# Order of VectorE's passes, halves of the attention output, and the engine of one byte plane in a fused transformer block

### Which function is being tuned?

```python
h = layernorm(x) * (1 + ca) + sa                  # modulation from c and wmod, per batch
q, v = h @ Wq.T, h @ Wv.T
state[t] = decay * state[t - 1] + v[t]            # one decay for each of 16 heads
y = layernorm(q * state) * gamma + beta
x = x + ga * ((y * silu(h @ Wg.T)) @ Wo.T)
m = layernorm(x) * (1 + cb) + sb
drive = relu(m @ W_fc.T) ** 2 @ W_proj.T          # 1024 hidden channels
x = x + gb * spikes(drive) / 5                    # spikes: 0 to 5, a step function of drive
```

### What does the change do?

In VectorE's slot, y times gate comes behind one threshold pass rather than two, and the scans come behind two rather than three; the third pass goes behind q times state. TensorE no longer waits for the whole scan of tile s+2 ahead of the attention output, but for scan half k ahead of output half k. The upper 16-bit plane of y is made by GpSimd, between its second and third low part; ScalarE makes the lower one alone.

```diff
--- before.py
+++ after.py
@@ -264,6 +264,12 @@
 
         def half(ap, k):
             return ap[:, k * T:(k + 1) * T]
+
+        def plane(j):
+            return planes[:, :, j, :].rearrange("q h (c p) -> q h c p", c=C)
+
+        def y_bits(j):
+            return y[:, :, :].bitcast(U16).rearrange("q h (p c j) -> q j h c p", c=C, j=2)[:, j, :, :, :]
 
         y_planes = nc.dram_tensor("y_planes", [2 * D, T], U16, kind="Internal").ap()
         stat_rows = {k: nc.dram_tensor(f"stat_rows_{k}", [2, T], F32, kind="Internal").ap() for k in "xym"}
@@ -408,9 +414,19 @@
                 nc.gpsimd.tensor_tensor(sq_lo[:, k, :], sq[:, k % SQ, :], sq_hi[:, k, :].bitcast(F32),
                                         ALU.subtract).then_inc(sq_lo_ready, 1)
 
+            def upper_plane(s):
+                wait(pool, planes_out, 16 * (s + A - FIRST["y"]))
+                wait(pool, y_ready, s + A + 1)
+                nc.gpsimd.tensor_copy(plane(1), y_bits(1)).then_inc(planes_ready, 1)
+
             def slot(s, p):
                 if live(s, 0):
-                    for k in range(4):
+                    for k in range(2):
+                        low(s, k)
+                if live(s, A) and not goes_back("y", s):
+                    upper_plane(s)
+                if live(s, 0):
+                    for k in range(2, 4):
                         low(s, k)
                 if live(s, B):
                     inverse_std("m", s + B)
@@ -542,11 +558,7 @@
                 n = s + A - FIRST["y"]
                 wait(act, planes_out, 16 * n)
                 wait(act, y_ready, s + A + 1)
-                for j in range(2):
-                    nc.scalar.activation(
-                        planes[:, :, j, :].rearrange("q h (c p) -> q h c p", c=C),
-                        y[:, :, :].bitcast(U16).rearrange("q h (p c j) -> q j h c p", c=C, j=2)[:, j, :, :, :],
-                        ACT.Copy).then_inc(planes_ready, 1)
+                nc.scalar.activation(plane(0), y_bits(0), ACT.Copy).then_inc(planes_ready, 1)
 
             def slot(s, p):
                 if ends(s):
@@ -841,14 +853,12 @@
                     spike_pass(s, 0)
                 if last_z:
                     z_low(s)
+                if live(s, B) and not last_z:
+                    gated(s)
                 if live(s, E):
                     spike_pass(s, 1)
-                if live(s, B) and not last_z:
-                    gated(s)
                 if starts(s):
                     stats_of("x", s - 1, 1)
-                if live(s, E):
-                    spike_pass(s, 2)
                 if live(s, A) and not starts(s):
                     scan(s, p, [0])
                 if live(s, B) and not last_z:
@@ -862,6 +872,7 @@
                     wait(dve, z_lo_ready, s + B + 1)
                     q_times_state(s, p)
                 if live(s, E):
+                    spike_pass(s, 2)
                     spike_pass(s, 3)
                 if live(s, B):
                     attn_residual(s, p)
@@ -1055,6 +1066,8 @@
                 wait(pe, z_hi_ready, s + B + 1)
                 parts = [(wo_hi[:, j, :], wo_lo[:, j, :], z_hi[:, j, :], z_lo[:, j, :]) for j in range(H)]
                 for k in range(H):
+                    if live(s, A) and not before(s):
+                        wait(pe, scanned, H * (s + A) + k + 1)
                     product(half(o_sums(s), k), parts, k * P,
                             (z_lo_ready, s + B + 1) if k == 0 else None).then_inc(attn_summed, 1)
 
@@ -1095,8 +1108,6 @@
                     wait(pe, gate_ready, s + A)
                     queries(s, p)
                 if live(s, B):
-                    if live(s, A):
-                        wait(pe, scanned, H * (s + A + 1))
                     if starts(s):
                         pe.wait_ge(y_ready, s + A + 1)
                     attn_out(s, p)
```

### What does the profiler show before the change?

The page is one execution under the profiler, slowest core; times in us unless marked ns, Lnnn a source line. Parts: engine busy times, 40 slices in busy tenths (PEclk is TensorE's granted clock), DMA queues, the critical chain, the costliest instruction groups (busy, mean ns, idle before and its releaser), DMA issues.

```text
span 663.0 us, 7281 instructions
## 1 busy us (share of the span) xinstructions
PE 602.3 (91%) x2560; PEld 483.2 (73%) x2560; DVE 517.8 (78%) x858; ACT 425.0 (64%) x572; POOL 271.3 (41%) x235
## 2 busy tenths in 40 slices
PE   5977998989899898989989898998989989899995
PEld 5864887868688786868868686786868868688874
DVE  4698679798887979788787988878888786956366
ACT  3435867668486766848577685666758567366751
POOL 1352544516344451724336163452724335143540
PEclk9999899989989998998989899798999979899999
DMA  8312443335444344444533355243544424020000
GB/s 347 117 76 95 100 141 111 104 142 133 131 108 140 104 107 148 126 130 109 146 90 102 127 129 158 65 116 138 128 128 110 143 66 127 0 65 1 32 33 32
DMA packets 58420, 73.00 MB, mean 110 GB/s; under 512 B 40464, under 2 KB 40464, under 8 KB 58128
## 3 DMA queue, kind: packets, MB, share of 16 engines
q1 hardware_dynamic: 58096, 71.75, 36.3%
q10 hardware_dynamic: 288, 0.79, 0.3%
HBM read 50.34 MB, written 15.37 MB: 99 GB/s over the span
## 4 chain that ended last, share of the span: by engine, by line
DVE 41%; PE 24%; DMA 13%; ACT 9%; POOL 6%; issue 2%; DVEq 0%; ACTq 0%
PE pair L984 10%; DMA rows_m<-stat_rows_m 10%; PE fc_ps L984 7%; DVE spikes L740 5%; PE drive L1026 5%; DVE state L748 5%; DVE m L704 4%; DVE m L711 4%; DVE z_lo L793 3%; DMA stat_rows_m<-moments_m 3%; POOL moments_m L402 3%; DVE y L789 3%; DVE spikes L737 2%; DVE m_lo L783 2%; DVE y L711 2%
## 5 line engine op out<-in xcount | busy, mean ns | idle before, releaser
L408 POOL TENSOR_TENSOR sq_lo<-hidden_f,sq_hi 128x512 fp32r<-128x512 f32 x126 | 175.6, 1397 | 300.3 <-ACT sq_hi L481 299.8
L471 ACT ACTIVATE hidden_f<-fc_ps 128x512 f32<-128x512 f32 x128 | 75.3, 589 | 51.5 <-PE fc_ps L984 51.1
L984 PE MATMUL fc_ps<-m_hi,fc_hi 128*128 128x512 f32 x256 | 104.1, 407 | 0.0
L1026 PE MATMUL drive<-sq_hi,proj_hi 128*128 128x512 f32 x256 | 101.8, 398 | 0.8 <-DVE x L757 0.8
L984 PE MATMUL fc_ps<-m_hi,fc_lo 128*128 128x512 f32 x256 | 101.9, 398 | 0.0
L1026 PE MATMUL drive<-sq_hi,proj_lo 128*128 128x512 f32 x256 | 101.6, 397 | 0.0
L1026 PE MATMUL drive<-sq_lo,proj_hi 128*128 128x512 f32 x256 | 101.6, 397 | 0.0
L481 ACT ACTIVATE sq_hi<-hidden_f 128x512 fp32r<-128x512 f32 x128 | 80.6, 630 | 3.7 <-DVE hidden_f L807 0.2
L984 PE MATMUL fc_ps<-m_lo,fc_hi 128*128 128x512 f32 x256 | 80.8, 397 | 0.0
L477 ACT ACTIVATE hidden_f<-hidden_f 128x512 f32<-128x512 f32 x124 | 78.3, 632 | 3.9
L546 ACT ACTIVATE by_token<-y 128x1024 uint16<-128x1024 uint16 x26 | 52.4, 2064 | 39.3 <-DVE y L777 39.3
(11 more groups left out here) (120 smaller groups left out, 1069.0 us busy)
## 6 DMA issues: line engine op xcount, KB each, us to landing
xt<-x_tok SPq DMA_DIRECT2D x16, 512.0 KB, 6.0
xc<-x_ch SPq DMA_DIRECT2D x16, 512.0 KB, 7.5
out_ch<-x SPq DMA_DIRECT2D x15, 512.0 KB, 4.1
h<-x_ch SPq DMA_DIRECT2D x14, 512.0 KB, 6.8
rows_x<-stat_rows_x SPq DMA_DIRECT2D x14, 512.0 KB, 5.0
rows_m<-stat_rows_m SPq DMA_DIRECT2D x14, 512.0 KB, 4.9
y_planes<-by_token SPq DMA_DIRECT2D x13, 512.0 KB, 2.8
rows_y<-stat_rows_y SPq DMA_DIRECT2D x13, 512.0 KB, 3.6
```

The lines of the kernel that those rows point to most:

```text
L408: nc.gpsimd.tensor_tensor(sq_lo[:, k, :], sq[:, k % SQ, :], sq_hi[:, k, :].bitcast(F32), ALU.subtract).then_inc(sq_lo_ready, 1)
L471: nc.scalar.activation(relu[:, k % RELU, :], half(fc_ps, k % 2), ACT.Relu).then_inc(relu_ready, 1)
L984: last = nc.tensor.matmul(out, w[:, columns:columns + P], x, start=i == 0, stop=i == n - 1)
L1026: last = nc.tensor.matmul(half(drive, j), w[:, k, j * P:(j + 1) * P], x[:, k, :], start=k == 0 and i == 0, stop=k == F - 1 and i == 2)
```

### How long did it take before?

| what | before |
|---|---|
| median of 2 runs | 669.37 us |
| the profiled execution, its own time | 664.74 us |
| its span | 663.0 us |
| mean granted TensorE clock | 0.962 |
| TensorE busy | 602.3 us (91%) |
| VectorE busy | 517.8 us (78%) |
| ScalarE busy | 425.0 us (64%) |
| GpSimd busy | 271.3 us (41%) |

### What was expected?

The prediction took VectorE's sequence in each tile slot, with the statistics' round trip through memory, to set the period. Saving 1.9 us a slot over 13 or 14 slots gave 25 us, so likeliest 643 us, range 628 to 658.

### What happened to the run time?

The changed kernel takes 625.8 us (median of 11 runs, 624.82 to 627.3). The kernel before, measured beside it, takes 665.95 us (median of 10 runs). The profiled execution has a span of 624.5 us, after 663.0 us.

A forecast was written before the change was run, and what follows sets the result against it.

The forecast's parts named there:

- the term on VectorE's chain: VectorE's waits at the attention residual (1.4 us) and for transposed x1 (0.43 us) go: 1.9 us a slot.
- gets to the hidden chunks earlier: ScalarE loses one copy of 2.06 us in each slot and reaches the hidden chunks earlier; no gain given.
- the earlier scans: VectorE's scans come one threshold pass, 1.22 us, earlier, so TensorE should be done before VectorE reaches the attention residual.
- that TensorE keeps part of its wait: Ahead of the attention output, TensorE keeps part of its 2.6 us wait if VectorE's sequence sets the period; no further gain.
- GpSimd's copy: Plane of 1024 columns on GpSimd, idle then: 2 to 3.5 us, its chunks and m's variance power hardly late.
- The feared slowdown of VectorE beside it: Rival: GpSimd's copy takes 5 us or more, slows VectorE's passes, delays chunks; about 690 us; slower had chance 0.05.

### Why was the prediction wrong?

The prediction was 643 us, with a range of 628 to 658 us; measured were 625.8 us. The direction was right, the size too small by 17 us. About 3 us of that is the base: it subtracted 25 us from 669 us, the median of two runs of the kernel before, which is 666 us over ten. That alone is more than the 2.2 us by which the time lies below the range. The rest is a gain of 40 us where 25 to 26 us were summed.

**The main cause.** The kernel is bound by a loop through VectorE, once in each slot (the stretch in which every engine works off its list once): threshold passes, scans, attention residual, statistics of m, their way through GpSimd and memory, and back. The change shortens that loop from 39.29 to 36.27 us a slot, 3.02 us on the mean of twelve slots, 39 us over the 13 slots. Of the 3.02 us, 2.03 us lie ahead of the statistics of m, because TensorE starts the attention output behind the first half of the scan and is done before VectorE comes to the residual. The other 1.0 us lies behind their start. GpSimd makes the low part of each chunk of the hidden channels by a subtraction. In the kernel before, that of chunk 3 ran beside VectorE's subtractions on h (the first step in normalising h of a later tile) and ahead of GpSimd's variance step (its first step on the variance of m); in two of the twelve slots chunk 2 met the first subtraction too. In the changed kernel the low part of chunk 3 is over before either. That makes the stretch from the statistics of m to its moments 0.61 us shorter, and the one from the moments to the variance step 0.39 us.

**Right: the term on VectorE's chain.** The prediction read 1.9 us a slot from three waits of VectorE for TensorE, 0.64, 0.80 and 0.43 us. Measured are 2.03 us. That a reading of one slot comes so close is partly luck, as the statistics start anywhere from 15.73 to 18.44 us in the twelve slots of the kernel before. With one part alone put into the old kernel, the wait by halves (scan half k ahead of output half k), the statistics start at 15.13 us into the slot instead of 17.17 us. They are enough for this term, but they are not its only source: in the changed kernel with the whole scan awaited again, the statistics start at 15.60 us on the mean, so 1.57 of the 2.03 us are there without them. It was also right that TensorE's own wait and its slow matmuls would add nothing to this term.

**Wrong: the sum ended at the statistics of m.** The prediction said that ScalarE "gets to the hidden chunks earlier", and gave this no price. Nor did it price what an earlier y does to the chunks. Together they are the missing third. ScalarE feeds GpSimd's chunks, and GpSimd's subtractions and VectorE's hold each other up: the first subtraction on h takes 0.69 us alone and took 1.83 us in six of twelve slots of the kernel before, where chunk 3 started with it. The trace of before had this pair of rows at one start time, 267.27 us. In the changed kernel chunk 3 starts 3.94 us earlier in the slot, the subtraction only 2.0 us; 1.95 us of that are lost again with both planes on ScalarE, and 1.26 us with VectorE's old order. With both 16-bit planes of y made by ScalarE again the changed kernel took 636.2 us instead of 625.8 us, although the statistics started no later; with chunk 3 then moved behind the variance step, at the same load of ScalarE, it took 628.2 us. So it is chiefly chunk 3's place, not ScalarE's time, that counts.

**Half right: the earlier scans.** The prediction took moving the passes as a help for TensorE. That holds where TensorE awaits the whole scan, as the 15.60 us show. With the halves awaited one by one it is not needed: with VectorE's old order put back into the changed kernel, that kernel took 633.8 us, but the statistics did not start later (15.13 us). There the order acts through the earlier y, the earlier planes, and again chunk 3, whose meeting with the subtraction returned (1.35 us).

**Right in kind: that TensorE keeps part of its wait.** Its wait for the scan fell from 37.1 to 5.7 us, and another 7.6 us now stand ahead of the transposing of x1, the sum of attention and residual. The granted clock rose from 0.962 to 0.995. In the kernel before, TensorE stood still for 3.06 us and then ran its next 3.1 us at 0.50, the lower of its two levels (1.2 of 2.4 GHz), with matmuls 0.43 us apart; in the changed kernel the pause is 0.46 us and the level stays at 1.00. The higher clock is not the gain by itself: with the waits by halves alone in the old kernel it was 0.995 as well, and the kernel took 648.1 us. The first matmul behind the pause, before and after:

```profile
257.42 0.79 PE L984 MATMUL pair<-z_hi,wo_hi 128*128 128x512 f32 x1 [3.06 <-DVE state L748]
```

```profile
248.56 0.50 PE L995 MATMUL pair<-z_hi,wo_hi 128*128 128x512 f32 x1 [0.46 <-DVE state L760]
```

The view of the kernel before by stretches (microseconds, then busy time of each engine, the granted clock in the third column from the end), ahead of the pause, behind it, and later, and then the changed kernel around its pause:

```profile
250.00:254.00 4.00, 4.00 (x19) 3.19 (x17) 4.00 (x4) 2.51 (x5) 0.18 (x1) 1.00 0.96 374
257.40:260.50 3.10, 3.08 (x7) 2.48 (x8) 2.36 (x3) 1.68 (x1) 0.00 (x0) 0.50 0.00 0
261.50:264.00 2.50, 2.50 (x13) 1.99 (x12) 1.92 (x3) 1.89 (x2) 0.00 (x0) 1.00 0.06 24
```

```profile
248.50:250.50 2.00, 1.94 (x8) 1.61 (x9) 1.87 (x3) 0.54 (x1) 0.50 (x1) 1.00 0.00 0
```

**Right: GpSimd's copy.** The estimate for the 16-bit plane that GpSimd took over was 2 to 3.5 us in idle time; measured are 2.05 us, and it delays neither chunk 2 nor chunk 3. The feared slowdown of VectorE beside it did not come: two threshold passes in a row beside the copy took 2.48 us together, and two in a row with GpSimd idle, in the kernel before, took 2.48 us too.

**The parts do not add up.** Undone one at a time from the changed kernel, the planes cost 10.4 us, the waits by halves 11.8 us and the order 8.0 us, 30.2 us together, where the whole is worth 40 us. The halves alone bring 20 us to the kernel before. Moving chunks 2 and 3 behind the variance step as well brings it to 636.1 us, not to 625.8 us. There the postponed work falls beside the subtractions on m (1334 ns each, 1121 ns in the changed kernel), and VectorE waits 16.8 us for the late planes, while its wait for the rows of m falls from 34.0 to 23.2 us. How much each of these costs stays open.

### What carries over to other kernels?

When a change moves one engine's passes forward in a loop, look at which instructions of the others they will newly run beside, or cease to; rows of one operation with two durations (0.69 and 1.83 us) are the sign, and the price is found by putting the other engine's timeline beside them. The gain of a removed wait is only the first term: here a third of it lay in where GpSimd's work fell afterwards, and the same removed wait alone, put into the old kernel, gave back 0.8 of its 2.0 us a slot. If GpSimd's work must run beside something, place it beside VectorE passes that read one operand from PSUM: here such passes lost nothing.

### What did the runs show of the hardware?

A VectorE subtraction of two SBUF tensors (128x512, float32) takes 0.69 us alone. When a GpSimd subtraction of two SBUF tensors (1.29 us) starts with it, one of the two is held up: in six slots of the kernel before VectorE's took 1.83 us and GpSimd's 1.29 us, in four VectorE's 0.69 us and GpSimd's 1.84 us. VectorE's takes 1.50 us when GpSimd's starts 0.3 us earlier, as with the waits by halves alone, and 1.35 us when it starts 0.5 us earlier, as with the old order of passes. In all three cases it ends 0.54 or 0.55 us behind GpSimd's. VectorE's passes over PSUM with one SBUF input keep their time beside GpSimd: two threshold passes took 2.48 us beside the copy and without it. The Trainium skill, "SBUF — State Buffer", section "Who interferes with whom", says that a VectorE instruction with two SBUF inputs contends with a GpSimd instruction that reads SBUF, that one with at most one SBUF input does not, and that the second to issue blocks until the first is through. The traces agree on the first two, and nearly on the third: VectorE's subtraction that began with GpSimd's took 1.14 us longer than alone, beside an instruction of 1.29 us.

GpSimd's copy of 1024 16-bit elements a partition, the upper half of every float of y, read in steps of 16 bytes, takes 2.05 us, about what ScalarE takes for the same (2.08 us). The Trainium skill, "GPSIMD Engine Reference", section 3.1, gives some 1.8 cycles an element at 1.2 GHz as the best case of a tight loop, which would be an estimate of 1.54 us for 1024 elements. The measurement is 0.5 us above it.
